# Layer 0 attention: relative values one step later, and turning in 128-column units

### What is the reference?

```python
rel = jnp.tril(idx[:, None] - idx[None, :])
rk = embk[rel]
rv = embv[rel]
att1 = jnp.einsum('bhtd,bhsd->bhts', q, k) * scale
att2 = jnp.einsum('bhtd,tsd->bhts', q, rk)
att = jnp.where(causal[None, None], att1 + att2, -jnp.inf)
att = jax.nn.softmax(att, axis=-1)
y1 = jnp.einsum('bhts,bhsd->bhtd', att, v)
y2 = jnp.einsum('bhts,tsd->bhtd', att, rv)
y = (y1 + y2).transpose(0, 2, 1, 3).reshape(b, t, c)
return y @ Wproj + bproj
```

### What does the change do?

Turning goes through the row of 2n columns (both blocks of 32 queries side by side, n keys each) in units of 128 columns, so a unit can hold the end of one block and the start of the other: 1, 2, 3 and 4 units in the four steps of a round, where there were 2, 2, 4 and 4. ScalarE copies a unit that holds two pieces in two instructions of 64 partitions: 2, 2, 5 and 4 copies, where there were 2, 2, 4 and 4. `rel_values` of a step is issued one step later, between two parts of the turning, and its mask on VectorE follows. The first block's score matmuls leave out the last 32 keys, which lie in the future of all its queries.

```diff
+        def units(m):
+
+            w, h = P, P // 2
+            return ([[(0, 0, h, 0, 0), (h, 0, h, 0, 1)]],
+                    [[(0, 0, w, 0, 0)], [(0, 0, w, 0, 1)]],
+                    [[(0, 0, w, 0, 0)], [(0, 0, h, 1, 0), (h, 0, h, 0, 1)], [(0, h, h, 0, 1), (h, 0, h, 1, 1)]],
+                    [[(0, 0, w, 0, 0)], [(0, 0, w, 1, 0)], [(0, 0, w, 0, 1)], [(0, 0, w, 1, 1)]])[m % NP]
...
-            return 12 * b + (0, 2, 4, 8)[j]
+            return 10 * b + (0, 1, 3, 6)[j]
+
+        def copies(m):
+
+            b, j = place(m)
+            return 13 * b + (0, 2, 4, 9)[j]
+
+        def copies_through(t):
+
+            return 13 * (t // 10) + (2, 3, 4, 5, 7, 9, 10, 11, 12, 13)[t % 10]
...
-                        pe.matmul(ps_s[:, p, s * n:(s + 1) * n], a.q_diag[rows(p), b % 2, 2 * j + s, :], a.kT[rows(p), b * T:b * T + n],
-                                  start=s == 0, stop=False, skip_group_check=True)
+                        seen = n - BLOCK * (1 - s)
+                        pe.matmul(ps_s[:, p, s * n:s * n + seen], a.q_diag[rows(p), b % 2, 2 * j + s, :],
+                                  a.kT[rows(p), b * T:b * T + seen], start=s == 0, stop=False, skip_group_check=True)
...
-            def turn(m, s):
-                n = keys(m)
+            def turn(m, part):
+                n = len(units(m))
+                half = (n + 1) // 2
                 pe.wait_ge(expd, m + 1)
-                t = turns(m) + s * len(chunks(m))
-                for ch, ks in chunks(m):
-                    wait(pe, copied, t - 1)
+                for u in range(part * half, min(n, half + part * half)):
+                    t = turns(m) + u
+                    if t >= 2:
+                        pe.wait_ge(copied, copies_through(t - 2))
                     for p in range(GROUPS):
-                        at = s * n + ch * P
-                        x = pe.transpose(ps_t[0:ks, t % 2, p * P:(p + 1) * P], prob[:, m % 2, p, at:at + ks], k.ident[:, :])
+                        x = pe.transpose(ps_t[:, t % 2, p * P:(p + 1) * P], prob[:, m % 2, p, u * P:(u + 1) * P], k.ident[:, :])
                     x.then_inc(turned, 1)
-                    t += 1
 
             def rel_values(m):
                 b, j = place(m)
-                pe.wait_ge(copied, turns(m + 1))
+                pe.wait_ge(copied, copies(m + 1))
                 wait(pe, rel_masked, m)
...
                     if exists(m - 1):
                         turn(m - 1, 0)
+                    if exists(m - 2):
+                        rel_values(m - 2)
+                    if exists(m - 1):
                         turn(m - 1, 1)
                     if b >= 2:
                         project(b - 2)
...
                     if exists(m - 1):
                         turn(m - 1, 0)
-                        turn(m - 1, 1)
+                    if exists(m - 2):
+                        rel_values(m - 2)
                 elif j == 2:
                     if exists(m - 1):
                         turn(m - 1, 0)
+                    if exists(m - 2):
+                        rel_values(m - 2)
+                    if exists(m - 1):
                         turn(m - 1, 1)
                     if tail:
                         values(b - 1, 1)
...
                     if tail:
                         denominators(b - 1)
+                    if exists(m - 2):
+                        rel_values(m - 2)
                     if exists(m - 1):
                         turn(m - 1, 1)
                     if tail:
                         fold(b - 1, (0, 1, 2))
-                if exists(m - 1):
-                    rel_values(m - 1)
...
-                if exists(m - 2):
-                    mask(m - 2)
+                if exists(m - 3):
+                    mask(m - 3)
...
-            def copy(m, s):
-                j = m % NP
-                t = turns(m) + s * len(chunks(m))
-                for ch, ks in chunks(m):
+            def copy(m):
+                j, t = m % NP, turns(m)
+                for unit in units(m):
                     act.wait_ge(turned, t + 1)
-                    act.activation(probT[0:ks, store(m, ch), :, (2 * j + s) % 4, :],
-                                   ps_t[0:ks, t % 2, :].rearrange("p (g c) -> p g c", g=GROUPS), ACT.Copy).then_inc(copied, 1)
+                    for row, to, n, ch, s in unit:
+                        act.activation(probT[to:to + n, store(m, ch), :, (2 * j + s) % 4, :],
+                                       ps_t[row:row + n, t % 2, :].rearrange("p (g c) -> p g c", g=GROUPS),
+                                       ACT.Copy).then_inc(copied, 1)
                     t += 1
```

More of the change, by code:

```diff
@@ L740, in values @@
             def values(b, half):
-                pe.wait_ge(copied, turns(NP * b + 2 * half + 2))
+                pe.wait_ge(copied, copies(NP * b + 2 * half + 2))
                 pe.wait_ge(v_ready, b + 1)
@@ L884, in _ @@
                 if exists(m - 1):
-                    copy(m - 1, 0)
-                    copy(m - 1, 1)
+                    copy(m - 1)
                 if exists(m):
```

### Where does the old version spend its time?

One profiled execution on the slowest core, in us unless ns is written; L12 is line 12 of the kernel. 1 busy time (PEld: TensorE's weight loads), 2 busy tenths in 40 slices (PEclk: granted clock), 3 DMA queues, 4 the chain that ended last, 5 costly groups with the idle time before them and its releaser, 6 DMA issues. The chain is left out here.

```text
span 1444.8 us, 42738 instructions
## 1 busy us (share of the span) xinstructions
PE 1117.7 (77%) x17694; PEld 890.7 (62%) x17694; DVE 844.2 (58%) x1685; ACT 687.8 (48%) x1508; POOL 525.1 (36%) x592
## 2 busy tenths in 40 slices
PE   6678888898889865677766587899976598888873
PEld 4466776677667754566666554555544487777762
DVE  4577777777768757200000176889867655555665
ACT  5444444444434444332333374677755454444553
POOL 4322342342342100466666301121210156766661
PEclk9999999999999977788898689899997799999997
DMA  7522222222221020444445620000003154444466
GB/s 212 155 46 40 40 45 42 40 45 43 41 40 19 4 53 23 117 126 119 128 128 146 158 52 1 1 1 1 2 2 103 53 163 143 153 142 148 151 184 180
DMA packets 151312, 118.90 MB, mean 82 GB/s; under 512 B 37552, under 2 KB 128912, under 8 KB 150608
## 3 DMA queue, kind: packets, MB, share of 16 engines
q1 hardware_dynamic: 142032, 97.54, 26.4%
q0 software_dynamic: 9088, 18.63, 4.2%
HBM read 98.18 MB, written 21.00 MB: 82 GB/s over the span
## 5 line engine op out<-in xcount | busy, mean ns | idle before, releaser
L1877 ACT ACTIVATE act_x_m<-ps_h_x_m,fc_bias_x_m 128x256 f32<-128x256 f32 (+1 forms) x480 | 180.9, 453 | 261.8 <-PE ps_h_x_m L1835 152.8
L1835 PE MATMUL ps_h_x_m<-x_T_x_m,fc_x_m 128*128 128x256 f32 (+1 forms) x960 | 225.3, 390 | 69.8 <-issue 39.4
L1835 PEld LDWEIGHTS ps_h_x_m<-x_T_x_m,fc_x_m 128*128 128x128 f32 x960 | 178.7, 209 | 97.1 <-issue 72.4
L871 ACT ACTIVATE probT<-ps_t 128x512 f32<-128x512 f32 (+1 forms) x192 | 104.1, 591 | 189.0 <-PE ps_t L721 189.0
L1985 POOL DMA_INDIRECT x_rows_x_m<-h_dram,token_m x142 | 139.9, 985 | 112.3 <-POOLq L1542 71.9
L1995 POOL DMA_INDIRECT y_dram<-y_x_m,dest_m x142 | 141.0, 993 | 105.1 <-DVE y_x_m L1921 49.0
L1854 PE MATMUL ps_o_x_m<-proj_x_m,act_x_m 128*128 128x128 f32 x1136 | 152.7, 290 | 23.8 <-DVE act_x_m L1899 22.6
L1854 PEld LDWEIGHTS ps_o_x_m<-proj_x_m,act_x_m 128*128 128x128 f32 x1136 | 144.8, 206 | 26.9 <-DVE act_x_m L1899 25.1
L816 DVE TENSOR_REDUCE neg_max<-ps_s 128x8 f32<-128x512 f32 (+1 forms) x64 | 95.4, 1490 | 90.6 <-PE ps_s L707 90.6
L1921 DVE TENSOR_TENSOR y_x_m<-ps_o_x_m,out_rows_m 128x256 f32<-128x256 f32 (+1 forms) x40 | 15.8, 394 | 216.4 <-DMA q_dram<-qT 105.5
L721 PE MATMUL ps_t<-ident,prob 128*128 128x128 f32 (+1 forms) x768 | 108.4, 286 | 6.1 <-ACT probT L871 5.1
(11 more groups left out here) (297 smaller groups left out, 2011.7 us busy)
## 6 DMA issues: line engine op xcount, KB each, us to landing
q_spread<-q_dram SPq DMA_DIRECT2D x256, 64.0 KB
fc_x_m<-L_ffn_c_fc SPq DMA_DIRECT2D x40, 256.0 KB
proj_x_m<-L_ffn_c_proj SPq DMA_DIRECT2D x40, 256.0 KB
fc_x_m<-L_ffn_Wi SPq DMA_DIRECT2D x40, 256.0 KB
fc_x_m<-L_ffn_Wg SPq DMA_DIRECT2D x40, 256.0 KB
proj_x_m<-L_ffn_Wo SPq DMA_DIRECT2D x40, 256.0 KB
got_m<-y_dram SPq DMA_DIRECT2D x32, 256.0 KB, 4.8
h_dram<-h_rows_m SPq DMA_DIRECT2D x16, 256.0 KB, 2.3
```

The source lines that it names most:

```text
L871: act.activation(probT[0:ks, store(m, ch), :, (2 * j + s) % 4, :], ps_t[0:ks, t % 2, :].rearrange("p (g c) -> p g c", g=GROUPS), ACT.Copy) ...
L1835: m = pe.matmul(ps_h[:, l, g, f % 2, 0:w], fc[:, slot, l, f * P:(f + 1) * P], x_T[:, slot % 2, 0:w], start=True, stop=True)
L1877: m = act.activation(out[:, slot % 2, f, 0:w], ps_h[:, l, g, f % 2, 0:w], ACT.Tanh if l else ACT.Gelu, scale=0.5 if l else 1.0, bias=fc_bi ...
```

### How long did it take before?

| what | before |
|---|---|
| median of 3 runs | 1434.47 us (1432.27 to 1442.64) |
| the profiled execution | 1446.55 us, span 1444.8 us |
| granted clock, mean | 0.909 |
| layer 0 attention steps in the trace | about 72 to 505 us |
| PE busy in 100 to 500 us | some 42 to 45 of each 50 us |
| VectorE busy in 100 to 500 us | some 35 to 40 of each 50 us |
| ScalarE busy in 100 to 500 us | some 19 to 24 of each 50 us |

### Faster or slower?

The kernel now needs 2.4% less time.

The changed kernel took 1404.81 us (median of 10 runs, 1395.73 to 1422.71) against 1438.74 us for the kernel before in as many runs. The ratio is 0.976 with a 95% interval of 0.972 to 0.980: faster by 2.4%, some 34 us. The profiled executions span 1444.8 and 1412.7 us.

The account below looks back on a forecast made before the run. TensorE carries layer 0 attention, and VectorE's subtraction caps the gain: about 43 us gross, 2.7 us a round, becomes near 2.0 us a round, 32 us over 16 rounds. Forecast 1403 us, range 1390 to 1421.

Parts of the forecast that it names:

- its largest term: Layer 0 attention: relative values no longer wait for copies, 17.9 us; most of turning's 5.1 us buffer wait goes.
- The issue gaps: PE in layer 0 attention: may stay and take some gain back, or be covered by the wait; no size.
- 18.1 us for 128 transposes: Turning on PE: from 12 to 10 units of four transposes, 128 of 768 go, of 108.4 us for all.
- the step of 128 keys: Subtraction ends at 266.23, next scores start at 267.03, so at most 0.8 us can go.
- the step of 192 keys: This step already waits for VectorE's subtraction; no gain was counted here.
- VectorE's cap: Steps of layer 0 attention: next scores must wait for VectorE's subtraction, which caps the gain.
- The step of 64 keys: Layer 0 attention: about 0.65 us gained in this step of each round.
- The step of 256 keys: Subtraction ends at 279.83, PE free near 280.4 without an issue gap; some 0.5 of 1.0 us saved counts.
- the predicted 2.0: Gain per round of layer 0 attention: near 2.0 us, 32 us over 16 rounds.
- Shorter score matmuls: Scores on PE in layer 0 attention: shorter first score matmuls give perhaps 2 us.
- The route to a slower kernel: ScalarE's exponentials delayed, PE waits some 2.5 us more a round, near 1442 us; slower by over 1%: 0.04.

### Why was the prediction right, and where it was off?

**The main cause of the gain is that PE no longer waits for copies that it has just made necessary.** In the kernel before, relative values came straight after the turning of the same step and waited 17.9 us in all for ScalarE to copy it out; the turning waited another 5.1 us for a free bank. After the change both lines are gone. With the new order alone, old turning units and full score matmuls, the kernel took 0.9846 of the time before (0.978 to 0.991), with PE as busy as before; with the new units alone it took 0.9986 (0.9945 to 1.0026). The prediction named these 23 us as its largest term, and forecast 1403 us; the kernel took 1404.8.

**That the number came so near is partly luck.** Of the 23.0 us, 8.2 came back as a longer wait for VectorE's subtraction. The issue gaps, in which PE waits for nothing that the profile names, were given no size ("may stay and take some back, or be covered by the wait"); they fell by 9.6 us, and with the order alone by 12.2. PE's busy time fell by 5.0 us where the prediction took away some 20 us of work, in part because PE ran 17 us longer at the lower clock.

**The turning was mis-sized, by price and by worth.** The prediction took 18.1 us for 128 transposes, their share of the 108.4 us in which all 768 kept PE busy. With the units alone, in the old order, PE's busy time fell by 12.9 us: eight transposes in a row take 1.09 us, four take 0.66, so the second four cost 0.43 and not half of 1.09. The Trainium skill's "Perfetto Trace Analysis", in its opening note, calls matmul busy time a bad metric for how close a kernel is to roofline, because matmuls are pipelined; the 1.09 and 0.66 us show the overlap. Nor is the turning's time free to take: alone it gave no measurable gain, since the wait for copies grew from 17.9 to 28.3 us. Only with the new order does the step of 128 keys fall, from 4.88 to 4.35 us (medians), and then a part comes back in the step of 192 keys: 6.07 us in the changed kernel against 5.74 with the same order and trim and the old units. The kernel with order and trim alone took 0.979 of the time before (0.974 to 0.984), which can't be told from the whole change's 0.976 (0.972 to 0.980).

**VectorE's cap held, but its size came from one round.** The step of 128 keys was to lose at most 0.8 us, because VectorE's subtraction ended that much before the next scores; it lost 0.88 on average. The round that was read took 5.87 us and held an issue gap of 0.54 us ahead of VectorE's maximum, so there was more than 0.8 us to gain; in the changed kernel's trace the same round takes 4.36 us and ends with the subtraction, 0.06 us before the next scores. The step of 64 keys was to lose 0.65 and lost 0.59. In the whole stage PE's wait for the subtraction rose from 9.8 to 18.0 us.

**The step of 256 keys was sized from one round, and too low.** Of 1.0 us saved there only 0.5 was to count. It lost 1.14 us on average. The prediction set the issue gap of 1.71 us aside, but the median step before was 8.75 us against 7.24 in the shortest round: gaps were the rule there. Now the step ends with the subtraction at 7.11 us in the median round, and most gaps lie inside its time.

**The step of 192 keys was the step of the prediction that failed.** It already waited for VectorE, so it was to stay as it was; its mean grew from 5.81 to 6.63 us. Gaps of PE's issue now fall into it, 4.9 us in all against 0.4 before, in part among its scores, ahead of VectorE's two instructions, where no wait covers them. In the traces most of the growth comes with the new turning units: with the new order, the trim and the old units the mean was 6.03 us. In the worst round a gap of 2.55 us was followed by 6.8 us at the lower clock, and the step took 11.27 us. "The issue gaps may stay and take some back" named the risk, without a size. The error and the one before it cancel: 0.64 us gained above the forecast, 0.82 lost, so the round's 1.79 us came near the predicted 2.0.

**Shorter score matmuls** were put at some 2 us. They took 0.05 us from each of the steps of 192 and 256 keys; in the whole time they can't be told from noise.

The route to a slower kernel, late exponentials on ScalarE, hardly showed: PE waited 2.5 us for them in the whole stage, where it had been 1.0.

What stays open: how the last 0.9% between the order alone (0.9846) and the whole change (0.976) is shared by units and trim, since the intervals overlap; and the issue gaps. In the traces of the eight profiled kernels each of the 218 gaps ended 1.2 to 1.8 us after a 16 KB block of the program had landed by DMA, which points to PE waiting for its instructions; no run tested it.

### What carries over to other kernels?

Put work whose inputs are still on their way through another engine one step later, between two pieces of independent work; that gain needs no instruction less. Before cutting work on a busy engine, look at what its next instruction waits for: if that wait ends at a fixed time, less work only makes it longer. Read the slack in every round, not in one, and ask what gaps the wait that you take away has been covering.

### What did the runs show of the hardware?

TensorE's clock is worth watching even where PE is nine tenths busy. In the stage of the changed kernel the granted clock fell to 0.5 in seven stretches, 41 us in all, against four stretches and 24 us before; the fall at 308.3 us came inside an issue gap of 2.55 us in the scores of a step of 192 keys, and that step took 11.27 us. Another gap of 1.8 us was followed by no fall. The Trainium skill's "TensorE: Matmul & The Clock Gate", in "Part 1: The HAM clock gate", describes a gate with these two levels that follows how busy PE has lately been; the trace agrees in the levels, 1.00 and 0.50. A price: the changed kernel's PE was busy 376.7 us in the stage, with the units alone and the old order 368.8, though the changed kernel's score matmuls are shorter; it had 17 us more at the lower clock. The order alone had 17 us at the lower clock and the order with the trim 10, so the 41 are not a trait of the new order. Order and units together had 37 us, the changed kernel with VectorE's maximum halved 20; whether the units bring the falls was not settled.

ScalarE's copy of 64 partitions takes as long as one of 128: the trace before has 581 and 595 ns. So splitting a copy by partitions doubles its time. Here ScalarE's busy time in the stage rose from 190.4 to 204.9 us of 420, and PE's wait for its exponentials by 1.5 us.
